# Blocks 0 to 7 as single pieces on SyncE's queue, the pairs behind them on GpSimd's queue

## What was changed

Pieces are now blocks 0 to 7 singly and twelve pairs behind them. Blocks 0 to 3 (the opening) are each loaded as two halves, X and ADJ, laid out for it in HBM; ScalarE makes the high part of X and VectorE that of ADJ. Blocks 4 to 7 are single pieces that are handled as the pairs are. SyncE issues blocks 0 to 7, and the weight and the other small loads once a certain pair has landed. GpSimd issues the twelve pairs: the first two without a wait, the next ones when their slots of the ring have been split.

```diff
-SINGLES = 2 * KB
+OPENING = 2 * KB
+SINGLES = 4 * KB
 PIECES = [(b, b + 1) for b in range(SINGLES)] + [(b, b + KB) for b in range(SINGLES, BLOCKS, KB)]
...
-WEIGHT_AFTER = 10
-RESIDUAL_AFTER = 13
+WEIGHT_AFTER = 12
+RESIDUAL_AFTER = 15
...
         def _(sp):
-            for i, (first, behind) in enumerate(PIECES):
-                if behind > RAW_BLOCKS:
-
-                    before = piece_of(behind - 1 - RAW_BLOCKS)
...
-                if i == 0:
-                    sp.dma_start(raw[:, 0, X], first_block[X]).then_inc(first_x_landed, DMA)
-                    sp.dma_start(raw[:, 0, ADJ], first_block[ADJ]).then_inc(landed[0], DMA)
-                elif i < SINGLES:
-                    sp.dma_start(raw[:, i], single_blocks[:, i - 1]).then_inc(landed[i], DMA)
+            for i in range(SINGLES):
+                if i < OPENING:
+                    sp.dma_start(raw[:, i, X], opening_blocks[:, i, X]).then_inc(opening_x_landed[i], DMA)
+                    sp.dma_start(raw[:, i, ADJ], opening_blocks[:, i, ADJ]).then_inc(landed[i], DMA)
                 else:
-                    sp.dma_start(raw[:, ring((first, behind), RAW_BLOCKS)],
-                                 double_blocks[:, i - SINGLES]).then_inc(landed[i], DMA)
-                if i == WEIGHT_AFTER - 2:
-                    sp.dma_start(w_raw[:], weight_blocks).then_inc(weight_landed, DMA)
-                if i == WEIGHT_AFTER:
-                    sp.dma_start(bias_all[:], bias.unsqueeze(0).to_broadcast([P, FEATURES])).then_inc(bias_landed, DMA)
-                    sp.dma_start(residual[:], x_tiles).then_inc(rows_landed, DMA)
-                    sp.dma_start(eye_raw[:], identity).then_inc(eye_landed, DMA)
+                    sp.dma_start(raw[:, i], single_blocks[:, i - OPENING]).then_inc(landed[i], DMA)
+            sp.wait_ge(landed[WEIGHT_AFTER - 3], DMA)
+            sp.dma_start(w_raw[:], weight_blocks).then_inc(weight_landed, DMA)
+            sp.wait_ge(landed[WEIGHT_AFTER - 1], DMA)
...
         def _(pool):
 
+            for i, (first, behind) in enumerate(PIECES[SINGLES:], SINGLES):
+                if behind > RAW_BLOCKS:
+
+                    before = piece_of(behind - 1 - RAW_BLOCKS)
+                    if before < OPENING:
+                        pool.wait_ge(adj_lo_ready, before + 1)
+                    else:
+                        pool.wait_ge(lo_ready, before - OPENING + 1)
+                pool.dma_start(raw[:, ring((first, behind), RAW_BLOCKS)],
+                               double_blocks[:, i - SINGLES]).then_inc(landed[i], DMA)
+
             pool.wait_ge(bias_landed, DMA)
...
-                if i < SINGLES:
-                    act.wait_ge(first_x_landed if i == 0 else landed[i], DMA)
+                if i < OPENING:
+                    act.wait_ge(opening_x_landed[i], DMA)
                     nc.scalar.activation(hi[:, i, X], raw[:, i, X], ACT.Copy).then_inc(x_hi_ready, 1)
-                    if i > 0:
-                        nc.scalar.activation(hi[:, i, ADJ], raw[:, i, ADJ], ACT.Copy).then_inc(adj_hi_ready, 1)
...
-                if i < SINGLES:
-                    if i == 0:
-
-                        dve.wait_ge(landed[0], DMA)
-                        nc.vector.tensor_copy(hi[:, 0, ADJ], raw[:, 0, ADJ]).then_inc(first_adj_hi_ready, 1)
-
+                if i < OPENING:
+                    dve.wait_ge(landed[i], DMA)
+                    nc.vector.tensor_copy(hi[:, i, ADJ], raw[:, i, ADJ]).then_inc(adj_hi_ready, 1)
                     dve.wait_ge(x_hi_ready, i + 1)
```

More of the change, by code:

```diff
@@ L73, in build_program @@
     out = nc.dram_tensor("out", [ROWS, FEATURES], FP32, kind="ExternalOutput").ap()
-    first_block = operands[0:P].rearrange("p (s j) -> (p s) j", s=2).rearrange("(s p) j -> s p j", s=2)
-    single_blocks = operands[P:SINGLES * P].rearrange("(k p) (s j) -> p k s j", p=P, s=2)
+    opening_blocks = operands[0:OPENING * P].rearrange("p (s j) -> (p s) j", s=2).rearrange("(k s p) j -> p k s j", s=2, p=P)
+    single_blocks = operands[OPENING * P:SINGLES * P].rearrange("(k p) (s j) -> p k s j", p=P, s=2)
     double_blocks = operands[SINGLES * P:].rearrange("(c p b) (s j) -> p c b s j", p=P, b=KB, s=2)
@@ L117, in build_program @@
         acc = ctx.enter_context(nc.psum_tensor("acc", [P, TILES, FEATURES], FP32))
-        first_x_landed = sem("first_x_landed")
+        opening_x_landed = [sem(f"opening_x_landed{i}") for i in range(OPENING)]
         landed = [sem(f"landed{i}") for i in range(len(PIECES))]
@@ L133, in build_program @@
         x_lo_ready = sem("x_lo_ready")
-        first_adj_hi_ready = sem("first_adj_hi_ready")
         adj_hi_ready = sem("adj_hi_ready")
@@ L170, in _ @@
         def _(sp):
-            for i, (first, behind) in enumerate(PIECES):
-                if behind > RAW_BLOCKS:
-                    before = piece_of(behind - 1 - RAW_BLOCKS)
[L175 to L178, removed]
-                if i == 0:
-                    sp.dma_start(raw[:, 0, X], first_block[X]).then_inc(first_x_landed, DMA)
-                    sp.dma_start(raw[:, 0, ADJ], first_block[ADJ]).then_inc(landed[0], DMA)
-                elif i < SINGLES:
-                    sp.dma_start(raw[:, i], single_blocks[:, i - 1]).then_inc(landed[i], DMA)
-                else:
-                    sp.dma_start(raw[:, ring((first, behind), RAW_BLOCKS)],
-                                 double_blocks[:, i - SINGLES]).then_inc(landed[i], DMA)
-                if i == WEIGHT_AFTER - 2:
-                    sp.dma_start(w_raw[:], weight_blocks).then_inc(weight_landed, DMA)
-                if i == WEIGHT_AFTER:
-                    sp.dma_start(bias_all[:], bias.unsqueeze(0).to_broadcast([P, FEATURES])).then_inc(bias_landed, DMA)
-                    sp.dma_start(residual[:], x_tiles).then_inc(rows_landed, DMA)
-                    sp.dma_start(eye_raw[:], identity).then_inc(eye_landed, DMA)
+            for i in range(SINGLES):
+                if i < OPENING:
+                    sp.dma_start(raw[:, i, X], opening_blocks[:, i, X]).then_inc(opening_x_landed[i], DMA)
+                    sp.dma_start(raw[:, i, ADJ], opening_blocks[:, i, ADJ]).then_inc(landed[i], DMA)
+                else:
+                    sp.dma_start(raw[:, i], single_blocks[:, i - OPENING]).then_inc(landed[i], DMA)
+            sp.wait_ge(landed[WEIGHT_AFTER - 3], DMA)
+            sp.dma_start(w_raw[:], weight_blocks).then_inc(weight_landed, DMA)
+            sp.wait_ge(landed[WEIGHT_AFTER - 1], DMA)
+            sp.dma_start(bias_all[:], bias.unsqueeze(0).to_broadcast([P, FEATURES])).then_inc(bias_landed, DMA)
+            sp.dma_start(residual[:], x_tiles).then_inc(rows_landed, DMA)
+            sp.dma_start(eye_raw[:], identity).then_inc(eye_landed, DMA)
             for t in range(TILES):
@@ L276, in _ @@
                                             ALU.subtract).then_inc(x_lo_ready, 1)
[L277 to L280, removed]
+                    dve.wait_ge(adj_hi_ready, i + 1)
                     nc.vector.tensor_tensor(lo[:, i, ADJ], raw[:, i, ADJ], hi[:, i, ADJ].bitcast(FP32),
@@ L283, in _ @@
                 else:
-                    dve.wait_ge(hi_ready, i - SINGLES + 1)
+                    dve.wait_ge(hi_ready, i - OPENING + 1)
                     nc.vector.tensor_tensor(lo[:, part], raw[:, source], hi[:, part].bitcast(FP32),
@@ L403, in _ @@
                 nc.tensor.matmul(acc[:, 0, 0:WARM_COLUMNS], zeros[:, 0:P], zeros[:], start=True, stop=True)
-            pe.wait_ge(first_x_landed, DMA)
+            pe.wait_ge(opening_x_landed[0], DMA)
             for _ in range(WARM_AFTER_X):
                 nc.tensor.matmul(acc[:, 0, 0:WARM_COLUMNS], zeros[:, 0:P], zeros[:], start=True, stop=True)
-            for i, (k, _) in enumerate(PIECES[:SINGLES]):
+            for i, (k, _) in enumerate(PIECES[:OPENING]):
                 pe.wait_ge(x_hi_ready, i + 1)
[L411 to L414, removed]
+                pe.wait_ge(adj_hi_ready, i + 1)
                 for f in range(FBLOCKS):
@@ L423, in _ @@
                 last.then_inc(pieces_multiplied, 1)
-            for i, piece in enumerate(PIECES[SINGLES:MAIN_PIECES], SINGLES):
-                pe.wait_ge(lo_ready, i - SINGLES + 1)
+            for i, piece in enumerate(PIECES[OPENING:MAIN_PIECES], OPENING):
+                pe.wait_ge(lo_ready, i - OPENING + 1)
                 for f in range(FBLOCKS):
@@ L461, in laid_out @@
     pairs = np.stack([x, adj_rows.T], axis=1)
-    first = pairs[:P].transpose(1, 0, 2).reshape(P, PAIR)
-    return np.ascontiguousarray(np.concatenate([first, pairs[P:].reshape(NODES - P, PAIR)]))
+    opening = pairs[:OPENING * P].reshape(OPENING, P, 2, FEATURES).transpose(0, 2, 1, 3).reshape(OPENING * P, PAIR)
+    return np.ascontiguousarray(np.concatenate([opening, pairs[OPENING * P:].reshape(NODES - OPENING * P, PAIR)]))
 def kernel(x, adj, L0_gnn_weight, L0_gnn_bias):
```

## The program it belongs to

```python
# x (4096, 512), adj (4096, 4096), weight (512, 512), bias (512), all float32
support = jnp.matmul(x, weight)
output = jnp.matmul(adj, support) + bias
y = x + output
return (y - y.mean(-1)) / sqrt(y.var(-1) + 1e-5)     # layer norm over the 512 features
```

## Where the time went without the edit

| | |
|---|---|
| time, median of 3 runs (lowest, highest) | 114.68 us (114.63, 114.85) |
| the profiled execution: time; span of its slowest core | 114.97 us; 113.4 us |
| spans of the eight cores | 111.8 to 113.4 us |
| TensorE (PE) busy | 104.9 us, 92% of the span |
| VectorE (DVE), ScalarE (ACT), GpSimd (POOL) busy | 52.2, 40.7, 6.1 us |
| granted TensorE clock, mean of the slowest core | 0.989 of full speed |
| DMA: HBM read, written | 19.20 MB, 1.05 MB |

### One profiled run, no edit

One profiled execution on the slowest core, in us unless ns is written; L12 is line 12 of the kernel. 1 busy time (PEld: TensorE's weight loads), 2 busy tenths in 40 slices (PEclk: granted clock), 3 DMA queues, 4 the chain that ended last, 5 costly groups with the idle time before them and its releaser, 6 DMA issues.

```text
span 113.4 us, 1325 instructions; the slowest of 8 cores (111.8 to 113.4 us)
## 1 busy us (share of the span) xinstructions
PE 104.9 (92%) x484; PEld 86.3 (76%) x484; DVE 52.2 (46%) x64; ACT 40.7 (36%) x38; POOL 6.1 (5%) x8
## 2 busy tenths in 40 slices
PE   4998997799999999999999999999999999999910
PEld 3786884688888888888888888888888888888900
DVE  0314906845860778038774352617000222267961
ACT  4205637356606480066824233342000222212360
POOL 0000000000000004950000000000000000000000
PEclk9999999999999999999999999999999999999995
DMA  0989999999999999999998300000000000000224
GB/s 35 248 228 325 316 292 335 335 352 259 376 335 296 291 326 301 312 338 358 324 338 298 159 9 0 6 0 3 0 0 0 0 0 0 0 6 0 92 92 185
DMA packets 4662, 20.33 MB, mean 179 GB/s; under 512 B 432, under 2 KB 560, under 8 KB 2864
## 3 DMA queue, kind: packets, MB, share of 16 engines
q1 hardware_dynamic: 4656, 20.25, 56.0%
HBM read 19.20 MB, written 1.05 MB: 179 GB/s over the span
## 4 chain that ended last, share of the span: by engine, by line
PE 77%; DMA 11%; DVE 4%; SPq 2%; ACT 2%; issue 1%; DVEq 0%; ACTq 0%
PE agg L389 23%; PE agg L390 23%; PE agg L391 23%; DMA raw<-operands 11%; PE acc L390 3%; PE acc L389 3%; PE acc L391 3%; DVE lo L285 2%; ACT hi L229 2%; SPq L183 1%; DVE normal L380 0%; SPq L181 0%; DVE std L338 0%; SPq L180 0%; DVE rstd L343 0%
## 5 line engine op out<-in xcount | busy, mean ns | idle before, releaser
L285 DVE TENSOR_TENSOR lo<-raw,hi 128x2048 fp32r<-128x2048 f32 x14 | 32.1, 2292 | 30.8 <-ACT hi L229 30.8
L389 PE MATMUL agg<-hi 128*128 128x512 f32 x112 | 43.7, 390 | 1.4 <-DVE lo L285 1.4
L391 PE MATMUL agg<-hi,lo 128*128 128x512 f32 x112 | 43.6, 389 | 0.0
L390 PE MATMUL agg<-lo,hi 128*128 128x512 f32 x112 | 43.6, 389 | 0.0
L229 ACT ACTIVATE hi<-raw 128x2048 fp32r<-128x2048 f32 x14 | 26.9, 1918 | 34.7 <-DMA raw<-operands 21.7
L389 PEld LDWEIGHTS agg<-hi 128*128 128x128 f32 x112 | 21.0, 188 | 6.2 <-issue 1.8
L391 PEld LDWEIGHTS agg<-hi,lo 128*128 128x128 f32 x112 | 21.0, 188 | 4.4
L390 PEld LDWEIGHTS agg<-lo,hi 128*128 128x128 f32 x112 | 21.0, 188 | 4.3
L297 DVE TENSOR_TENSOR agg_lo<-agg,agg_hi 128x512 fp32r<-128x512 f32 x4 | 2.8, 692 | 16.1 <-ACT agg_hi L244 16.1
L244 ACT ACTIVATE agg_hi<-agg 128x512 fp32r<-128x512 f32 x4 | 2.4, 597 | 18.1 <-PE agg L391 18.1
L209 POOL TENSOR_TENSOR residual<-residual,bias_all 128x512 f32<-128x512 f32 x4 | 5.9, 1506 | 43.3 <-DMA residual<-x_rows 43.3
(11 more groups left out here) (46 smaller groups left out, 52.2 us busy)
## 6 DMA issues: line engine op xcount, KB each, us to landing
raw<-operands SPq DMA_DIRECT2D x14, 1024.0 KB, 19.9
raw<-operands SPq DMA_DIRECT2D x3, 512.0 KB, 8.3
w_raw<-weight SPq DMA_DIRECT2D x1, 1024.0 KB, 19.8
residual<-x_rows SPq DMA_DIRECT2D x1, 1024.0 KB, 22.5
out<-normal SPq DMA_DIRECT2D x4, 256.0 KB, 2.0
raw<-operands SPq DMA_DIRECT2D x2, 256.0 KB, 2.9
bias_all<-bias SPq DMA_DIRECT2D x1, 256.0 KB, 19.3
eye_raw<-identity SPq DMA_DIRECT2D x1, 64.0 KB, 22.2
```

Of the source, the lines that this page charges most:

```text
L285: nc.vector.tensor_tensor(lo[:, part], raw[:, source], hi[:, part].bitcast(FP32), ALU.subtract).then_inc(lo_ready, 1)
L389: nc.tensor.matmul(target, left_hi, right_hi, start=start, stop=False)
L390: nc.tensor.matmul(target, left_hi, right_lo, start=False, stop=False)
L391: return nc.tensor.matmul(target, left_lo, right_hi, start=False, stop=stop)
```

## Measured

Change in run time: +6.1%.

The changed kernel takes 121.87 us (median of 4 runs, 121.67 to 122.03) against 114.77 us of the kernel before (its median with a fourth run): a ratio of 1.0612, 95% interval 1.0574 to 1.065, so 7.1 us slower. The span of the slowest core grew from 113.4 to 120.1 us, and all eight cores lie between 118.8 and 120.1 us.

What follows compares the result with a forecast made beforehand. The prediction took TensorE to bound the kernel, with time won or lost only in the opening. From 114.77 us, a 3.8 us loss at block 7 (5.3 us, discounted) gave 118.5 us, range 113.2 to 120.6.

Steps and rivals of the forecast that it cites:

- Equal shares: Opening loads: both queues split the full rate evenly, so block 7 lands after 9.0 MB, at about 32 us; 5.3 us lost.
- The discount: At block 7: the 5.3 us loss taken as 3.8 us, as the second queue probably starts later and sometimes awaits ring space.
- the 32 worked out: Block 7's landing, at about 32 us with equal shares, after 16 blocks plus 1.2 blocks of lag, 9.0 MB.
- the loss at block 7: TensorE starts block 7 at 34 us against 28.7 before: 5.3 us lost with equal shares, taken as 3.8 us.
- The gain of the finer pieces: Opening: single pieces halve preparation of blocks 4 and 5 to about 2.1 us; with unchanged landings 1.7 us of waits go.
- both old waits: TensorE's opening waits, 0.3 us for block 1 and 1.4 us for blocks 4 and 5, vanish if landings stay.
- The other side: Opening: GpSimd's queue starts late or gets a small share, both waits vanish, time 113.0 us; chance of faster 0.28.

## Review

### Why the prediction was right in direction and too small

The forecast was 118.5 us, in a range of 113.2 to 120.6; the changed kernel took 121.87 us.

- **The main cause, as forecast in kind.** The prediction had the second queue deliver blocks 8 to 11 ahead of blocks that were needed first. That is what happened, and it is the cause. With all loads back on one queue and everything else of the change kept, the kernel took 113.91 us, 0.55% faster than the kernel before. With the second queue alone put into the kernel before, it took 124.68 us, 8.3% slower. The change as made took 121.87 us, 6.1% slower. The DMA engines were full in both kernels (302 GB/s between 9.5 and 15 us after, 325 before); the same bytes came in another order.

- **"Equal shares" was the step that failed first.** The prediction gave each queue half of the rate. By 5.34 us 0.69 MB had moved (130 GB/s), 0.52 of them block 0. By 15.28 us another 2.85 MB had moved (287 GB/s), and by then both early pairs, 2.1 MB, were there. So of these 2.85 MB GpSimd's queue got about 2.0, two thirds or a little more, and SyncE's the rest. GpSimd's rows were 8 KB, SyncE's 2 KB. With the pairs' rows cut to 2 KB, block 1 was complete at 12.7 to 13.9 us instead of 15.1 to 16.1, and the pairs came about 3 us later. The Trainium skill, in "DMA: Bandwidth & Descriptors", section "Queues, rings and completion order", says that a DMA engine takes turns between the queues it has work for, a whole packet at a time. No run here shows the turns themselves; a share that moved with the size of the rows doesn't contradict it. What exactly a turn is was not settled here.

- **The discount was half right and didn't matter.** The prediction worked out a loss of 5.3 us at block 7 for equal shares and cut it to 3.8, because the second queue would start later and sometimes wait for ring space. It did not start later: GpSimd issued its first two pairs between 1.56 and 2.8 us, beside SyncE's first transfers. They needed no ring space and were landed before block 1. The third pair did wait for space, until 17.69 us, and block 7 landed at 28.3 to 30.9 us, before the 32 worked out. But by then the time had been lost at block 1.

- **The wait sat elsewhere.** The prediction put the loss at block 7, at 32 us. TensorE waited once, 5.65 us, for block 1. The net growth of waiting, 5.65 less 1.73 us, is 3.9 us; that it matches the 3.8 is chance, since neither the share nor the place was right. With the pairs' rows cut to the 2 KB of SyncE's halves, block 7 did land at 31.7 to 33.3 us, as worked out, and the time was no better (122.34 us).

- **The clock was left out.** This is the missing term: the prediction put the cost behind a wait at nothing and gave no reason. After the 5.65 us of idling the granted clock was 0.50 over the whole of block 1, the level of 1.2 GHz, and 0.78 between 20 and 25 us. Block 1 took 5.3 us and block 2 3.2 us instead of 2.7 each: 3.0 us on the slowest core, 1.5 to 2.7 on the others. The 3.9 us of waiting and these 3.0 are the loss of 6.7 us between the slowest cores, less small gaps. With TensorE kept busy on zeros through the wait, the clock stayed at 1.00 and these blocks ran at full speed. The Trainium skill tells of the same in "TensorE: Matmul & The Clock Gate", section "HAM oscillation — how this bites in real kernels": a DMA wait lets the clock fall, and the work behind it starts slowly; this trace agrees. But the 3.0 us could not be won back whole. With the clock held the kernel still took 121.07 us: other cores had lost less to the clock, and on four cores TensorE then stood for 0.7 to 1.6 us before block 7, which landed at 27.7 to 32.1 us.

- **The gain of the finer pieces was overrated.** The prediction said that both old waits, 1.7 us, would go if the landings stayed. They went, on all cores, when one queue carried everything; the median fell by 0.6 us only. The 1.7 us were those of one core; the others waited 0 to 1.4. In the kernel before the cores started block 0 between 6.94 and 8.49 us, and the late ones waited less: the core that started at 8.49 us waited for nothing and still had a span of 112.8 us, against 113.4 of the slowest. A wait on the slowest core is worth only the way to the next core that has no such wait.

- **The other side didn't come.** The case for a faster kernel needed GpSimd's queue to start late or get a small share. It did neither. And where it was made to start late, after block 7, blocks 1 to 7 came in time (block 1 by 9.0 us on every core), but the time was 124.51 us: the first pair came 8 us after its issue and cost the slowest core 2.6 us, and the residual rows, which are issued behind a pair, came so late that TensorE waited another 5.1 us near the end.

### What to carry to other kernels

When the DMA engines are full, a second queue adds no rate (304 GB/s over the first 60 us with two queues, 301 with one); it only gives up the order of need. Only GpSimd's queue was tried as the second. Ask of each queue which transfer it holds next and when its block is used, and count the shares by the sizes of the rows, not as halves. Where such a change makes TensorE wait, add what the clock costs behind the wait, and read the waits of all cores, not only of the slowest. Where a load is held back, follow also what is issued behind it.

### What the runs showed that was not expected

- Two queues share by something that goes with the size of the rows: about 2:1 for rows of 8 KB against 2 KB over the first stretch, with block 1's landing 2 to 3 us earlier when the rows were made equal.
- The pairs that GpSimd issued at 20.18 us into dry DMA engines landed first at 28.23 us (5.3 to 8.1 us from issue to landing over the cores); the rate was 138 GB/s from 20 to 25 us. A late start on an empty queue cost more than the megabyte's 3.4 us at 310 GB/s; why is open.
- In that same kernel the costliest wait, 4.3 to 6.1 us on seven cores, was not for a block but for the residual rows, through ScalarE's order of work; the core that nearly escaped it has a span of 114.5 us against 120.2 to 123.3.
- Cutting the pairs' rows to 2 KB, and also their transfers to 256 KB, made the wait for block 1 shorter, added waits at later blocks and left the total at 122.3 and 125.2 us. Only with all loads back in one queue, in the order of need, was the loss gone.
